# A graph-transformer block: a rebuilt opening and an earlier load of attention rows

## The edit

The opening is put in another order, and one load of the third layer is moved. The first weight piece is asked for behind three x tiles, tiles 3 and 4 behind it; the ten loads of bias rows move from the SP queue to ScalarE's, and the router's two loads get a semaphore of their own. GpSimd makes the negated means of the normalization, in place of VectorE. Tiles 3 and 4 are normalized and transposed behind the first and second product, their PSUM banks are taken from other lists, and the splits of the weight pieces are spread over the steps. The first chunk of one-hot tiles is made behind the last transposed tile, and the first count chunk stands one product later. Fourteen matmuls of the identity run on TensorE at the start; nothing reads them. The attention rows of the third layer (`load_a(2)`) are asked for in the middle of the second layer.

```diff
--- before.py
+++ after.py
@@ -48,11 +48,12 @@
 
 
 AHEAD = 3
-
-
-
-
-FIRST_CHUNK = 3
+WARM = 14
+
+
+
+
+FIRST_CHUNK = 4
 
 
 class Psum:
@@ -141,7 +142,12 @@
 
 
     between = {(half, fo): (lambda: some_count(1)) for half in range(2) for fo in range(KC) if half or fo >= FIRST_CHUNK}
-    between |= {(0, 0): lambda: (x_step("bounds", width=1, where=[4, 5]), x_step("xnT", 3)), (0, 1): lambda: x_step("xnT", 4)}
+    def use_banks(*which):
+        banks[:] = which
+
+    between |= {(0, 1): lambda: (x_step("bounds", width=1, where=[4, 5]), x_step("xnT", 3, where=[2, 3, 6, 7])),
+                (0, 2): lambda: x_step("xnT", 4, where=[2, 3, 6, 7]), (0, 3): lambda: use_banks(0, 1, 2, 3, 6, 7)}
+    use_banks(0, 1, 4, 5)
     h_steps("ah", between)
     for layer in range(L):
         for g in range(2):
@@ -244,8 +250,10 @@
 
 def pump_at(kind, name, args, n0):
 
+    if (name, *args) == ("ah", 0, 0):
+        return 1 - RING
     if kind == "H" and args[1] == 0:
-        return n0 - args[0]
+        return n0 - args[0] + (RAW - RING if args[0] == 1 else 0)
     if name == "proj" and args not in ((1, NT - 2), (1, NT - 1)):
         return n0 - 3 * args[0]
     return n0
@@ -482,7 +490,7 @@
         ln_stats, ln_mv = sem("ln_stats"), sem("ln_mv")
         pads, e_col_set, chunk_tile, chunk_used = sem("pads"), sem("e_col_set"), sem("chunk_tile"), sem("chunk_used")
         x_loaded = [sem(f"x_loaded{t}") for t in range(NT)]
-        e_loaded, c_loaded = sem("e_loaded"), sem("c_loaded")
+        e_loaded, c_loaded, r_loaded = sem("e_loaded"), sem("c_loaded"), sem("r_loaded")
         e_pad = sem("e_pad")
         consts, iota_set = sem("consts"), sem("iota_set")
         act_done, dve_done, pool_done = sem("act_done"), sem("dve_done"), sem("pool_done")
@@ -616,24 +624,21 @@
 
         @block.sync
         def _(sp):
-            for t in range(NT):
-                for p0, p1 in ((0, 112), (112, 125)):
-                    sp.dma_start(x_tm[p0:p1, t, :], a["x"][TT * t + p0:TT * t + p1, :]).then_inc(x_loaded[t], 16)
+            def load_x(*tiles):
+                for t in tiles:
+                    for p0, p1 in ((0, 112), (112, 125)):
+                        sp.dma_start(x_tm[p0:p1, t, :], a["x"][TT * t + p0:TT * t + p1, :]).then_inc(x_loaded[t], 16)
+
+            load_x(0, 1, 2)
             for n, (src, c) in enumerate(pieces):
+                if n == 1:
+                    load_x(3, 4)
                 if n >= RAW:
                     sp.wait_ge(w_lo_ready, n - RAW + 1)
                 sp.dma_start(w_raw[:, n % RAW, :].rearrange("p (k n) -> p k n", n=c), src).then_inc(w_landed[n % RAW], 16)
                 if n == RAW - 1:
-
-                    row = 0
-                    for name, sub in (("L0_gnn_b_ah", None), ("L0_gnn_b0", None), ("L0_gnn_b1", None), ("L0_gnn_b2", None),
-                                      ("L0_ffn_W1_b", slice(2 * D, 3 * D)), ("L0_ffn_W2_b", None), ("L0_ffn_ln1_w", None),
-                                      ("L0_ffn_ln1_b", None), ("L0_ffn_ln2_w", None), ("L0_ffn_ln2_b", None)):
-                        src = a[name] if sub is None else a[name][sub]
-                        sp.dma_start(bias_row[row:row + KC, :], src.rearrange("(k p) -> k p", p=128)).then_inc(c_loaded, 16)
-                        row += KC
-                    sp.dma_start(r_w[:, :, :], a["L0_ffn_r_w"].rearrange("(k p) n -> p k n", p=128)).then_inc(c_loaded, 16)
-                    sp.dma_start(r_b[:, :], a["L0_ffn_r_b"].rearrange("(a n) -> a n", a=1)).then_inc(c_loaded, 16)
+                    sp.dma_start(r_w[:, :, :], a["L0_ffn_r_w"].rearrange("(k p) n -> p k n", p=128)).then_inc(r_loaded, 16)
+                    sp.dma_start(r_b[:, :], a["L0_ffn_r_b"].rearrange("(a n) -> a n", a=1)).then_inc(r_loaded, 16)
             wait_filled(sp, ("av", MH // 2 - 1))
             sp.wait_ge(m_loaded[NT - 1], 32)
             for e in range(NE):
@@ -686,6 +691,9 @@
                 t = n % NT
                 pool.wait_ge(var_ready, n + 1)
                 pool.tensor_tensor(rstd[0:TT, t:t + 1], var_eps[0:TT, t:t + 1], neg_half[0:TT, 0:1], ALU.pow).then_inc(rstd_ready, 1)
+                pool.wait_ge(rstd_ready, n + 1)
+                pool.tensor_scalar(neg_mr[0:TT, t:t + 1], mv[0:TT, t, 0:1], rstd[0:TT, t:t + 1], -1.0, ALU.mult, ALU.mult
+                                   ).then_inc(nmr_ready, 1)
 
             for t in (f0_hi, f0_lo, f1_hi, f1_lo):
 
@@ -714,9 +722,9 @@
             pool.wait_ge(pads, 2)
             i = 0
             for layer in range(L):
-                if layer == 2:
-                    load_a(2)
                 for g in range(2):
+                    if (layer, g) == (1, 1):
+                        load_a(2)
                     for t in range(NT):
                         wait_freed(pool, ("h", layer, g, t))
                         pool.dma_start(h_scr[GH * layer + 2 * g:GH * layer + 2 * g + 2, TT * t:TT * t + TT, :].rearrange("h p c -> p h c"),
@@ -955,6 +963,10 @@
                 pe.wait_ge(gl_in, i + 1)
                 pe.matmul(ps[:, MISC + 2:MISC + 4], ones[:, :], gl[:, 12:14], start=True, stop=True).then_inc(gl_sum, 1)
 
+            pe.wait_ge(consts, 1)
+            for _ in range(WARM):
+                pe.matmul(ps[:, MISC:MISC + 128], ident[:, :], ident[:, :], start=True, stop=True)
+
             for kind, name, args, n0, job in STEPS:
                 b = begin(job) if job and name != "count" and kind != "Tb" else 0
                 if kind in "FTH":
@@ -1011,7 +1023,7 @@
                                         ident[0:EP, 0:EP], start=True, stop=True)
                     ins.then_inc(filled[b // 512], 1)
                 elif name == "biasT":
-                    pe.wait_ge(c_loaded, 16 * 12)
+                    pe.wait_ge(c_loaded, 16 * 10)
                     pe.transpose(ps[:, b:b + 60], bias_row[:, :], ident[0:60, 0:60]).then_inc(filled[b // 512], 1)
                 elif name == "chunk":
 
@@ -1114,6 +1126,7 @@
                     wait_freed(pe, PSUM.last[7])
                     pivot_sums(0)
                     wait_freed(pe, PSUM.last[6])
+                    pe.wait_ge(r_loaded, 32)
                     for i, col in enumerate((36, 42)):
                         for k in range(KC):
                             ins = pe.matmul(ps[0:1, ROWS + 16 + 8 * i:ROWS + 24 + 8 * i], bias_col[:, col + k:col + k + 1], r_w[:, k, :],
@@ -1200,6 +1213,13 @@
                 act.dma_start(e_int[0:full, i, :], a[name][0:full * 256].rearrange("(p n) -> p n", n=256)).then_inc(e_loaded, 16)
                 act.dma_start(e_int[full:EP, i, 0:E - full * 256],
                                a[name][full * 256:E].rearrange("(a n) -> a n", a=1)).then_inc(e_loaded, 16)
+            row = 0
+            for name, sub in (("L0_gnn_b_ah", None), ("L0_gnn_b0", None), ("L0_gnn_b1", None), ("L0_gnn_b2", None),
+                              ("L0_ffn_W1_b", slice(2 * D, 3 * D)), ("L0_ffn_W2_b", None), ("L0_ffn_ln1_w", None),
+                              ("L0_ffn_ln1_b", None), ("L0_ffn_ln2_w", None), ("L0_ffn_ln2_b", None)):
+                src = a[name] if sub is None else a[name][sub]
+                act.dma_start(bias_row[row:row + KC, :], src.rearrange("(k p) -> k p", p=128)).then_inc(c_loaded, 16)
+                row += KC
             split = [0]
 
             def pump(c, end=MOE0):
@@ -1270,10 +1290,13 @@
 
                     pump(pump_at(kind, name, args, n0))
                 b = pb0(job) if job else 0
+                if (name, *args) == ("ah", 0, 0):
+                    normalize(3, x_tm, x_tm)
+                    pump(2 - RING)
+                elif (name, *args) == ("ah", 1, 0):
+                    normalize(4, x_tm, x_tm)
                 if name == "biasT":
-                    pump(RAW - RING)
-                    normalize(3, x_tm, x_tm)
-                    normalize(4, x_tm, x_tm)
+                    pass
                 elif name == "count":
                     j, = args
                     wait_filled(act, job)
@@ -1291,6 +1314,8 @@
                     if name == "xnT" and t < 3:
                         for n in ((0, 1), (2,), ())[t]:
                             normalize(n, x_tm, x_tm)
+                        if t == 2:
+                            pump(1 - RING)
                     dst = f1_hi if name == "mT" else f0_hi
                     wait_filled(act, job)
                     act.activation(dst[:, :, TT * t:TT * t + TT], chunks_of(b), ACT.Copy).then_inc(hi_first, 1)
@@ -1459,13 +1484,6 @@
             def free(ins, key):
                 ins.then_inc(freed[PSUM.at[key][0]], 1)
 
-            def ln_mr(n):
-
-                t = n % NT
-                dve.wait_ge(rstd_ready, n + 1)
-                dve.scalar_tensor_tensor(out=neg_mr[0:TT, t:t + 1], in0=mv[0:TT, t, 0:1], scalar=-1.0, in1=rstd[0:TT, t:t + 1],
-                                         op0=ALU.mult, op1=ALU.mult).then_inc(nmr_ready, 1)
-
             def ln_tile(n, src):
 
```

(22 more changed lines are left out.)

## The program it belongs to

```python
def gat_conv(x, src, dst, W, a_src, a_dst, b):
    h = (x @ W).reshape(N, H, C)
    as_n, ad_n = (h * a_src).sum(-1), (h * a_dst).sum(-1)
    e = jax.nn.leaky_relu(as_n[src] + ad_n[dst], 0.2)
    p = jnp.exp(e - jax.ops.segment_max(e, dst, num_segments=N)[dst])
    alpha = p / (jax.ops.segment_sum(p, dst, num_segments=N)[dst] + 1e-16)
    return jax.ops.segment_sum(alpha[:, :, None] * h[src], dst, num_segments=N).reshape(N, H * C) + b

def gnn(xn):
    x1 = jax.nn.relu(xn @ W_ah + b_ah)
    xs = [jax.nn.relu(gat_conv(x1, src, dst, W, a_s, a_d, b)) for W, a_s, a_d, b in three_layers]
    return jax.nn.relu(jnp.concatenate(xs, axis=1) @ W_out + b_out)

xn = _layernorm(x)
x = x + gnn(xn) + mix(xn)        # mix: linear attention over 12 heads
x = x + ffn(_layernorm(x))       # ffn: attention, global layernorm, top-2 of 8 experts
```

## Where the time went without the edit

| | |
|---|---|
| time, median of 3 | 1268.84 us (1268.67 to 1271.42) |
| the profiled execution: time, span | 1267.67 us, 1265.9 us |
| TensorE busy | 1191.6 us (94%) |
| VectorE, ScalarE, GpSimd busy | 59%, 39%, 13% |
| mean granted TensorE clock | 0.977 |

### Profiler output for the unedited kernel

One profiled execution on the slowest core, in us unless ns is written; L12 is line 12 of the kernel. 1 busy time (PEld: TensorE's weight loads), 2 busy tenths in 40 slices (PEclk: granted clock), 3 DMA queues, 4 the chain that ended last, 5 costly groups with the idle time before them and its releaser, 6 DMA issues.

```text
span 1265.9 us, 20018 instructions
## 1 busy us (share of the span) xinstructions
PE 1191.6 (94%) x7793; PEld 1154.6 (91%) x7793; DVE 749.5 (59%) x1545; ACT 491.9 (39%) x761; POOL 166.4 (13%) x229
## 2 busy tenths in 40 slices
PE   5899989988999899989999879999999999999997
PEld 4788878988999899989999879999999999999997
DVE  6788875987677655456432467622662266236753
ACT  5222213256745746213113137512651265126500
POOL 2012222632211200232101110000000000000000
PEclk9899989998999899989999989999999999999998
DMA  7224344653523531732214424223222322232211
GB/s 180 74 76 117 84 98 129 173 150 118 140 75 84 133 95 39 241 102 76 75 46 144 145 76 122 66 75 88 76 64 75 88 76 64 77 86 76 63 38 61
DMA packets 142699, 122.34 MB, mean 97 GB/s; under 512 B 12240, under 2 KB 133204, under 8 KB 142610
## 3 DMA queue, kind: packets, MB, share of 16 engines
q1 hardware_dynamic: 125980, 79.60, 22.1%
q0 software_dynamic: 16304, 41.14, 11.9%
q10 hardware_dynamic: 326, 0.37, 0.1%
HBM read 107.39 MB, written 13.57 MB: 96 GB/s over the span
## 4 chain that ended last, share of the span: by engine, by line
PE 79%; DVE 10%; DMA 4%; ACT 3%; issue 2%; POOL 1%; DVEq 0%; SPq 0%; ACTq 0%
PE ps L900 51%; PE ps L911 16%; PE ps L994 7%; PE ps L1028 2%; DMA w_raw<-in_L_mix_w_proj_dram 2%; DVE w_lo L1449 1%; DVE junk L1533 1%; DVE prob L1514 1%; DVE oh_s L1577 1%; PE ps L923 1%; DMA a_bc<-in_L_gnn_a_dst_dram 1%; DMA as_row<-as_scr 1%; DMA x_tm<-in_x_dram 1%; DVE f_lo L1549 1%; PE ps L1086 1%
## 5 line engine op out<-in xcount | busy, mean ns | idle before, releaser
L900 PE MATMUL ps<-f_hi,w_hi 128*128 128x314 f32 x1008 | 248.1, 316 | 21.8 <-DVE f_lo L1549 9.4
L900 PE MATMUL ps<-f_lo,w_hi 128*128 128x314 f32 x1008 | 243.3, 311 | 0.0
L900 PE MATMUL ps<-f_hi,w_lo 128*128 128x314 f32 x1008 | 243.1, 311 | 0.0
L900 PEld LDWEIGHTS ps<-f_hi,w_hi 128*128 128x128 f32 x1008 | 176.4, 194 | 25.4 <-issue 12.2
L1449 DVE TENSOR_TENSOR w_lo<-w_raw,w_hi 128x768 fp32r<-128x768 f32 x185 | 178.4, 990 | 34.3 <-ACT w_hi L1211 33.8
L911 PE MATMUL ps<-w_hi,f_hi 128*125 128x384 f32 x540 | 187.8, 348 | 7.0 <-DVE w_lo L1449 4.9
L911 PE MATMUL ps<-w_lo,f_hi 128*125 128x384 f32 x540 | 184.0, 341 | 0.0
L911 PE MATMUL ps<-w_hi,f_lo 128*125 128x384 f32 x540 | 183.7, 340 | 0.0
L900 PEld LDWEIGHTS ps<-f_lo,w_hi 128*128 128x128 f32 x1008 | 175.7, 193 | 0.0
L900 PEld LDWEIGHTS ps<-f_hi,w_lo 128*128 128x128 f32 x1008 | 174.8, 192 | 0.0
L1402 ACT ACTIVATE w_hi<-w_raw 128x768 fp32r<-128x768 f32 x90 | 73.7, 841 | 167.8 <-PE ps L900 167.8
(11 more groups left out here) (250 smaller groups left out, 1513.5 us busy)
## 6 DMA issues: line engine op xcount, KB each, us to landing
w_raw<-in_L_ffn_proj_w_dram SPq DMA_DIRECT2D x48, 384.0 KB, 3.4
w_raw<-in_L_ffn_fc_w_dram SPq DMA_DIRECT2D x47, 384.0 KB, 3.6
w_raw<-in_L_ffn_W_w_dram SPq DMA_DIRECT2D x24, 384.0 KB, 3.8
rows<-mz_scr POOLq DMA_DIRECT2D x24, 312.5 KB, 5.5
w_raw<-in_L_gnn_W_dram SPq DMA_DIRECT2D x18, 384.0 KB, 3.7
w_raw<-in_L_mix_w_qkv_dram SPq DMA_DIRECT2D x18, 384.0 KB, 6.0
w_raw<-in_L_gnn_W_out_dram SPq DMA_DIRECT2D x18, 384.0 KB, 4.3
h_scr<-h_st POOLq DMA_DIRECT2D x30, 188.5 KB, 5.2
```

Of the source, the lines that this page charges most:

```text
L900: ins = pe.matmul(ps[:, b + o:b + o + HT], w, x[:, k, c0:c0 + HT], start=(k == 0 and i == 0), stop=(k == nk - 1 and i == 2))
```

## Timing with the edit

Run time stayed within half a per cent, down by 0.36%.

| | before | after |
|---|---|---|
| time, median | 1269.37 us (1268.67 to 1271.42) | 1265.82 us (1264.11 to 1267.17) |
| ratio, 95% interval | | 0.9964 (0.9951 to 0.9978) |
| the profiled execution: time, span | 1267.67 us, 1265.9 us | 1267.17 us, 1265.4 us |

The kernel became 3.5 us faster by the medians; 8.1 us were forecast, and 1265.82 lies above the forecast range. The two profiled executions differ by 0.5 us only: the one of before was faster than all six timed in the table, the one of after the slowest of its six.

A forecast was written before the change was run, and what follows sets the result against it. Both places changed were taken as bounded by another engine while TensorE waits; 6.4 us from the load plus 1.7 from the opening made 8.1, off 1268.8: 1260.7 us, expected between 1256 and 1264.5.

The forecast's parts named there:

- The load: Third graph layer: asking for its attention rows five tiles earlier ends VectorE's wait and TensorE's slow clock, 6.4 us.
- 4.4 of wait: Early third layer: VectorE's 4.37 us stand before its first attention sum, for the attention rows, is given back.
- 2.3 of slow clock: Early third layer: count matmuls and 18 products return to full speed on TensorE, 1.0 + 1.3 us.
- half a microsecond: Third layer: VectorE's own work before the next chunk, estimated behind TensorE by this much, takes a little back.
- The lead: Second to third layer: five tiles of 4.3 us, 21 us, cover the attention rows' 8.26 us landing.
- The opening: Kernel start: fourth product waits until about 33.5 instead of 35.19 and is still cold; some 1.7 us back.
- The first product: Opening: with banks and first chunk's order changed, it should start about 2.5 us earlier.
- The fillers: Opening: filler matmuls end before the first real transposes, and a warm first product only waits longer; no gain.
- behind the opening TensorE is nearly always busy, so the savings should reach the end: After the opening: TensorE is nearly always busy, so the summed 8.1 us should survive to the kernel's end.

## Looking back

### Why the prediction was right in two terms and wrong in the sum

The main cause of the measured outcome: the early load of the third layer's attention rows takes about 6 us off the layers, and moving one count chunk (a piece of the edge count, made from one-hot tiles that VectorE builds) one product later gives a large part of it back. In the traces the shift costs 2.5 to 3.8 us by the end of the layers. Alone on the kernel before, the load measured 1264.45 us against 1269.22 (4.8 us by the medians); the chunk shift alone measured 1273.98 against 1268.65; the whole change measured 1265.82 against 1269.37.

- *The load, forecast at 6.4 us.* Right in mechanism and nearly in size (the terms given, 4.4 of wait and 2.3 of slow clock less half a microsecond, make 6.2). In two pairs of kernels that differ only in the load, it takes 5.97 us off between the 21st and the 23rd tile of the layers. The lead was ample: the rows were asked for at 141 us, and VectorE first read them at 168.7.
- *The opening, forecast at 1.7 us, with the fourth product at about 33.5 and still cold.* The time and its cause were right: the product started at 33.37 in place of 35.19, held there by the late weight splits. The first product came 1.8 us earlier, not 2.5. The size is right partly by luck, as two misses cancel. The product was not all cold (granted clock 0.82 from 33 to 36 us, against 0.50 before), and at the sixth product the kernel was 2.35 us ahead for the same work (41.27 against 44.55, less one chunk of 0.93 not yet done). Then TensorE waited 1.64 us in place of 0.85 before the first product of the layers, which the kernel with the chunk shift alone does too (1.6 us). At the seventh tile it was 2.56 us ahead, with the one chunk not yet done: 1.6 us.
- *The fillers, forecast to give nothing.* Wrong by a microsecond at that place: without them the seventh tile came 1.0 us later, where traces with the same opening differ by 0.3 to 0.5. In the whole time this is not clear of noise (1266.94 us without them).
- *The step that failed: "behind the opening TensorE is nearly always busy, so the savings should reach the end".* The chunk shift was read as a detail of the opening, and its effect on the layers was put at nothing. Busy was true of TensorE (31.2 of the 32 us from 96 to 128 in the profile before), but VectorE was nearly as full: 28.2 us. Each count ends with a loop on VectorE, and each group of five tiles begins with three weight splits, 2.7 us together. The shift moved the loop of the second count one tile later, and the splits stayed where they were. The next chunk then started 2.8 us later, although TensorE came 2.6 us earlier, and TensorE waited 0.75 and 0.53 us. From the loop to that chunk it was 1.1 us longer than before, all of it idle time behind the loop that the trace does not explain, and the second wait fell on a one-hot operation that took 0.78 us in place of 0.37 while GpSimd issued a store. In the profiled execution the granted clock then fell to 0.70 of full for the next 5 us, and 18 products took 4.90 us in place of 3.36.
- *The sizes.* From the seventh to the 21st tile the changed kernel lost 3.7 us against the one before. About 1.5 of this is the slow clock, which only this trace has: without the fillers, with the load put back, and with the shift alone, the same stretch lost 1.6 to 2.1. At the tail of the last count, where loop and splits meet again, another 1.0 went (2.03 between two tiles, of which 1.07 is the tail's own work). Together 4.7, and 8.1 less 4.7 is 3.4, near the 3.5 measured. That agreement is partly luck: the trace is of the slowest of six executions, and it stood 2.64 us ahead at the end of the layers and 0.5 at its own end. With the chunk back in its place, the rest of the change stood 6.45 us ahead at the end of the layers and measured 1264.2 us.
- *What the rebuilt opening is worth.* Little either way. Without the shift its fourth product started at 33.98 and took 5.05 us (granted clock 0.50 from 34 to 36 us), and it stood 0.85 us ahead in the layers, 0.45 of which the kernel with the load alone has too, though its opening is the old one; with the shift it gains 1.6 us and loses more. All of the change without the load measured 1270.52 us, a ratio of 1.0002 (0.9988 to 1.0016).
- *What stays open.* Behind the layers all six traces fall back by 1.4 to 3.7 us against the trace of before. Two places are seen. The wait for the source sums' rows is 3.77 us in the trace of before, 5.4 to 6.2 in the others. And the three kernels that are farthest ahead (the load alone, the change with the chunk back, the change without fillers) each lose 3.0 us between 687 and 740 us of the trace of before, at a granted clock of 0.86 to 0.88 from 685 to 745, where the other four have 0.94 to 0.98. There is one trace of each kernel, and whether an early arrival brings this on was not tested.

### What to carry to other kernels

In a program whose engines walk one fixed list of steps, moving a step by one place moves everything that hangs on its count: before such a shift, lay out the second busiest engine tile by tile and look for two heavy pieces that now meet. A stage whose main engine is nearly always busy (31.2 of 32 us here) is no safe carrier of a saving if another engine is near 90% there (28.2 of 32). And when a change is made of several parts, price the small load that ends a visible wait on its own: here that move of two lines was worth as much as the whole change.

### What the runs showed of the hardware

The same two waits of about 0.75 and 0.53 us stood in four traces, and the granted clock fell behind them in only one of these (0.70 from 107 to 112 us, against 1.00 from 108 to 113 in the other three). There the loss between the seventh and the ninth tile was 3.0 us, in the other three 1.4. A wait of this length should be counted with the slow clock as a chance, not as a rule.

In the seven traces 28 of the 1,400 one-hot operations that write `oh_s` took 0.50 to 0.99 us, where the median is 0.38. All 28 ran while GpSimd issued a DMA; but most of those that ran beside such an issue kept to about 0.38 us.

The ten bias loads, moved to ScalarE's queue, were issued up to 8.92 us and held ScalarE until then, yet TensorE still waited for the last of them until 15.56 (the chain, and the timeline of TensorE; kernel after):

```profile
8.57 0.35 ACTq L1221
```

```profile
15.56 0.27 PE L1027 MATMUL ps<-ident,bias_row 60*128 60x60 f32 x1 [1.21 <-DMA bias_row<-in_L_ffn_ln_b_dram]
```

So 3 KB took over 6 us to be there while tiles and weights were being moved. The Trainium skill, "Trainium Kernel Development and Optimization", section Key Constraints, says that DMAs issued from the different queues run on the same 16 DMA engines and interleave, and that issuing from several engines saves only issue time. This trace fits that, with those 6.6 us from the end of the last issue to TensorE's start, while the DMAs moved 269 GB/s from 6 to 10 us and 240 from 10 to 14; no run here tests it.

The fillers (28 records for the 14 matmuls) ran from 2.20 to 8.15 us. The first transposes behind them began at 10.14 and took 0.83 us for six, where the kernel without fillers took 1.48:

```profile
2.20 5.95 PE L968 MATMUL ps<-ident 128*128 128x128 f32 x28 [2.20 <-POOL ident L678]
10.14 0.83 PE L925 MATMUL ps<-ident,x_tm 125*128 125x125 f32 x6 [2.00 <-ACT x_tm L1263]
11.17 1.46 PE L925 MATMUL ps<-ident,x_tm 125*128 125x125 f32 x6
```

The next six took 1.46 us. The full clock outlived the 2.0 us of idle time (granted clock 1.00 from 8.15 to 10.14 us) and fell when the engine was at work again (0.91 from 10.14 to 11.2 us, 0.50 from 11.2 to 12.7). In the traces of the changed kernel with the chunk back and with the load put back, which have the same fillers, all three groups of six took 0.81 to 0.83 us. So how long the fillers' speed lasts differs from trace to trace.
